# Gate in the output weights, two additions, and a norm moved to ScalarE in the mixing stage of a gated attention block

**Profile.** The page is one execution under the profiler, slowest core; times in us unless marked ns, Lnnn a source line. Parts: engine busy times, 40 slices in busy tenths (PEclk is TensorE's granted clock), DMA queues, the critical chain, the costliest instruction groups (busy, mean ns, idle before and its releaser), DMA issues. The chain is left out here.

```text
span 2406.7 us, 50182 instructions
## 1 busy us (share of the span) xinstructions
PE 1592.8 (66%) x19738; PEld 1163.3 (48%) x19738; DVE 1600.3 (66%) x2853; ACT 837.0 (35%) x1773; POOL 755.0 (31%) x694
## 2 busy tenths in 40 slices
PE   3788888822726999999699999657777610051610
PEld 1454555412725888888477777435555400041410
DVE  3788888827981323332187777689999789993035
ACT  0566666611212222222077777422222100030300
POOL 0255445530001111111133333055555200455446
PEclk8888889955865555555599999855555555586865
DMA  7343344389656434432255555155555210040478
GB/s 109 108 155 134 132 167 153 124 159 207 151 154 158 120 100 116 125 107 67 68 132 127 125 125 128 35 170 178 181 181 182 87 35 0 0 115 26 115 194 254
DMA packets 507831, 300.95 MB, mean 125 GB/s; under 512 B 253680, under 2 KB 490384, under 8 KB 507088
## 3 DMA queue, kind: packets, MB, share of 16 engines
q1 hardware_dynamic: 471632, 260.48, 39.4%
q0 software_dynamic: 8416, 21.28, 3.1%
q10 hardware_dynamic: 27552, 16.00, 3.1%
HBM read 184.91 MB, written 112.72 MB: 124 GB/s over the span
## 5 line engine op out<-in xcount | busy, mean ns | idle before, releaser
L449 DVE SCALAR_TENSOR_TENSOR acc<-proj,cw,acc 128x512 f32<-128x512 f32 x288 | 271.1, 942 | 58.3 <-ACT acc L413 50.2
L516 PE MATMUL pP<-hT,wqkv 128*128 128x512 f32 x384 | 218.0, 697 | 66.4 <-ACT acc L413 52.1
L1201 POOL TENSOR_TENSOR sq<-br 128x1024 f32<-128x1024 f32 x64 | 121.2, 1894 | 245.9 <-DMA ht<-hT_d 245.9
L951 DVE TENSOR_TENSOR state<-state,pSt 128x256 f32<-128x256 f32 x128 | 53.9, 421 | 149.3 <-PE pSt L1038 149.3
L916 POOL TENSOR_TENSOR mhalf<-mp,parity 128x256 f32<-128x256 f32 x64 | 39.3, 614 | 348.4 <-PE pU L1014 348.4
L803 PE MATMUL pf<-vwin,band 128*96 128x88 f32 x512 | 79.1, 333 | 93.6 <-DMA band<-taps_d 93.6
L516 PEld LDWEIGHTS pP<-hT,wqkv 128*128 128x128 f32 x384 | 75.1, 217 | 133.8 <-ACT acc L413 57.8
L1408 POOL TENSOR_TENSOR pr<-br,weight 128x1024 f32<-128x1024 f32 x64 | 123.7, 1932 | 51.3 <-DMA br<-qkv_d 51.0
L1515 PE MATMUL pW<-wo,oT 128*128 128x256 f32 x256 | 130.3, 664 | 0.4 <-ACT oT L1425 0.3
L1257 PE MATMUL pM<-bT,w1b 128*128 128x512 f32 x256 | 125.5, 612 | 0.0
L1485 DVE TENSOR_REDUCE mix<-pr 128x256 f32<-128x1024 f32 x64 | 122.8, 1919 | 3.6 <-POOL pr L1408 3.6
(11 more groups left out here) (230 smaller groups left out, 4417.0 us busy)
## 6 DMA issues: line engine op xcount, KB each, us to landing
br<-qkv_d SPq DMA_DIRECT2D x256, 128.0 KB, 2.6
qkv_d<-tm SPq DMA_DIRECT2D x48, 512.0 KB, 3.0
qk_d<-sil SPq DMA_DIRECT2D x32, 512.0 KB, 3.9
kv<-qkv_d SPq DMA_DIRECT2D x128, 128.0 KB, 3.1
br<-fir_d SPq DMA_DIRECT2D x128, 128.0 KB, 2.8
br<-delta_d SPq DMA_DIRECT2D x128, 128.0 KB, 2.7
xw<-in_x SPq DMA_DIRECT2D x16, 512.0 KB, 4.7
hT_d<-hT SPq DMA_DIRECT2D x16, 512.0 KB, 3.9
```

The lines of the kernel that those rows point to most:

```text
L449: dve.scalar_tensor_tensor(acc[:, m % 2, :], proj[:, m, at:at + WIN], cw[:, m, tap:tap + 1], acc[:, m % 2, :], ALU.mult, ALU.add).then_inc ...
L516: i = pe.matmul(pP[:, m % 2, :], wqkv[:, k, m // 2, (m % 2) * P:(m % 2 + 1) * P], hT[:, t % 2, k, :], start=(k == 0), stop=(k == KT - 1))
L951: dve.tensor_tensor(then, now, pS[:, n, :, 0:2 * D], ALU.add).then_inc(s_st[n].sem, 1)
L1201: pool.tensor_tensor(sq[:, t % 4, :, :], groups(t % 4), groups(t % 4), ALU.mult).then_inc(s_sq.sem, 1)
```

**Timings so far.**

| | before |
|---|---|
| median of 3 runs | 2401.98 us (2401.87 to 2407.66) |
| the profiled execution, its own time | 2408.79 us |
| span in the profile | 2406.7 us |
| PE / DVE / ACT / POOL busy | 66% / 66% / 35% / 31% |
| stretch 1750 to 1800 us, in the mixing stage: PE busy | 39.62 of 50 us |
| the same: DVE / ACT / POOL busy | 48.66 / 13.26 / 25.48 us |
| the same: granted PE clock, DMA share, GB/s | 0.50, 0.59, 182 |

**Computes.**

```python
mod = (_silu(L0_c) @ L0_wmod).reshape(L0_c.shape[0], 6, 1, -1)
sa, ca, ga, sb, cb, gb = (mod[:, 0], mod[:, 1], mod[:, 2], mod[:, 3], mod[:, 4], mod[:, 5])
ga = (2 * (ga >= 0) - 1) * jnp.maximum(jnp.abs(ga), 0.25)    # gb likewise
h = _layernorm(x) * (1 + ca) + sa
# in _L0_attn_ref, behind projections, convolutions, delta rule and gate weights w:
o = sum((w[..., i:i + 1] * branches[i] for i in range(4)))
o = o * jax.lax.rsqrt((o * o).mean(-1, keepdims=True) + 1e-05) * onorm_w
attn = o.reshape(b, l, NH * DV) @ Wo
x = x + ga * attn
h = _layernorm(x) * (1 + cb) + sb
# ffn: gate logits of h, eight Sinkhorn turns, top tokens of each expert, expert matmuls, scatter
x = x + gb * _L0_ffn_ref(h, ...)
```

**Patch.** The gate `ga` is multiplied into four copies of the output weights, one per sequence. The four weighted branches are summed by two VectorE additions in place of one strided reduction. The residual is added straight from PSUM on VectorE, where GpSimd did it in a step of its own. The second norm, without its modulation, is one ScalarE pass with a scale and a bias per token; its modulation `(1 + cb)`, `sb` is applied per channel as scale and bias of the eviction behind the transpose, which becomes two evictions of 128 columns each, in the mixing stage and in the routing stage. The first stage makes these two vectors by channel and no longer as broadcast rows.

```diff
@@ modulation
-            for w in range(2):
+            for n, w in enumerate((0, 1, 3, 4)):
...
-            for n in range(2 * B):
...
+            for b in range(B):
...
+                for n, w in enumerate((2, 5)):
...
@@ mix, on_pool
-                if (t := turn(u, 6, T)) is not None:
-                    after(pool, s_ga, t)
-                    landed(pool, s_xt, t)
-                    pool.tensor_tensor(x2[:, t % 4, :], x2[:, t % 4, :], xt[:, t % 4, :], ALU.add).then_inc(s_x2.sem, 1)
@@ mix, on_act
-                    act.activation(h2T[:, t % 2, :, :].rearrange("p k t -> p (k t)"), pH2[:, t % 2, 0:C], ACT.Copy).then_inc(s_eh.sem, 1)
+                    for k in range(KT):
+                        i = act.activation(h2T[:, t % 2, k, :], pH2[:, t % 2, k * P:(k + 1) * P], ACT.Identity,
+                                           bias=K.scT2[:, t // TPB, 0, k:k + 1], scale=K.scT2[:, t // TPB, 1, k:k + 1])
+                    i.then_inc(s_eh.sem, 1)
+                if (t := turn(u, 8, T)) is not None:
+                    after(act, s_nb, t)
+                    after(act, s_th, t, 4)
+                    slot_free(act, s_h2o, t)
+                    act.activation(h2[:, t % 4, :], x2[:, t % 4, :], ACT.Identity, bias=nb[:, t % 4:t % 4 + 1],
+                                   scale=mv[:, t % 4, 1:2]).then_inc(s_h.sem, 1)
@@ mix, on_dve
+            for b in range(B):
+                dve.tensor_tensor(wob[:, b, :, :], wo[:, :, :], K.rows[:, 0, b, :].unsqueeze(1).broadcast_to([P, KT, C]),
+                                  ALU.mult).then_inc(s_wo.sem, 1)
...
-                    dve.scalar_tensor_tensor(h2[:, s, :], x2[:, s, :], mv[:, s, 0:1], K.row(2, t), ALU.subtract, ALU.mult).then_inc(s_n.sem, 1)
...
-                    dve.scalar_tensor_tensor(h2[:, s, :], h2[:, s, :], mv[:, s, 1:2], K.row(1, t), ALU.mult, ALU.add).then_inc(s_h.sem, 1)
+                    dve.scalar_tensor_tensor(nb[:, s:s + 1], mv[:, s, 0:1], -1.0, mv[:, s, 1:2], ALU.mult, ALU.mult).then_inc(s_nb.sem, 1)
...
-                    dve.tensor_tensor(x2[:, s, :], pW[:, t % 2, 0:C], K.row(0, t), ALU.mult).then_inc(s_ga.sem, 1)
+                    landed(dve, s_xt, t)
+                    dve.tensor_tensor(x2[:, s, :], pW[:, t % 2, 0:C], xt[:, s, :], ALU.add).then_inc(s_x2.sem, 1)
...
+                    dve.tensor_tensor(two[:, t % 2, :, :], pr[:, s, 0:2, :], pr[:, s, 2:4, :], ALU.add).then_inc(s_tw.sem, 1)
                     after(dve, s_on, t, 4)
-                    dve.tensor_reduce(mixed[:, s, :], pr[:, s, :, :].rearrange("p n c -> p c n"), AX, ALU.add).then_inc(s_mx.sem, 1)
+                    after(dve, s_tw, t)
+                    dve.tensor_tensor(mixed[:, s, :], two[:, t % 2, 0, :], two[:, t % 2, 1, :], ALU.add).then_inc(s_mx.sem, 1)
@@ mix, on_pe
-                        i = pe.matmul(pW[:, t % 2, 0:C], oT[:, t % 2, k, :], wo[:, k, :], start=(k == 0), stop=(k == KT - 1))
+                        i = pe.matmul(pW[:, t % 2, 0:C], oT[:, t % 2, k, :], wob[:, t // TPB, k, :], start=(k == 0), stop=(k == KT - 1))
@@ route, on_act
-                    act.activation(hgT[:, t % 4, :], pT8[:, t % 2, 0:C], ACT.Copy).then_inc(s_ev.sem, 1)
+                    for k in range(KT):
+                        i = act.activation(hgT[:, t % 4, k * P:(k + 1) * P], pT8[:, t % 2, k * P:(k + 1) * P], ACT.Identity,
+                                           bias=K.scT2[:, b, 0, k:k + 1], scale=K.scT2[:, b, 1, k:k + 1])
+                    i.then_inc(s_ev.sem, 1)
```

More of the change, by code:

```diff
@@ L148, in modulation @@
         tapz = K.sb(st, "tapz", [P, KT, CH * STRIP])
-        pcol = K.ps(st, "pcol", [P, 2, KT, B])
+        pcol = K.ps(st, "pcol", [P, 4, KT, B])
         prow = K.ps(st, "prow", [P, 2, 512])
@@ L152, in modulation @@
         s_tapb, s_tapz, s_const, s_zero = p.sig(), p.sig(), p.sig(1, 1 + 2 * B), p.sig(1, 2)
-        s_silu, s_rep, s_col, s_cole = p.sig(), p.sig(), p.sig(), p.sig(1, 2)
-        s_row, s_rowe, s_sg, s_ab, s_rfin = p.sig(2 * B), p.sig(2 * B), p.sig(1, 4), p.sig(1, 2), p.sig(1, 3)
+        s_silu, s_rep, s_col, s_cole = p.sig(), p.sig(), p.sig(), p.sig(1, 4)
+        s_row, s_rowe, s_sg, s_ab, s_rfin = p.sig(B), p.sig(B), p.sig(1, 4), p.sig(1, 2), p.sig(1, 2)
         def on_sp():
@@ L193, in on_pe @@
             pe.wait_ge(s_silu.sem, s_silu.at(0))
-            for w in range(2):
+            for n, w in enumerate((0, 1, 3, 4)):
                 for m in range(KT):
                     for k in range(KT):
-                        i = pe.matmul(pcol[:, w, m, :], wmod[:, k, w * C + m * P:w * C + (m + 1) * P], cs[:, k, :],
+                        i = pe.matmul(pcol[:, n, m, :], wmod[:, k, w * C + m * P:w * C + (m + 1) * P], cs[:, k, :],
                                       start=(k == 0), stop=(k == KT - 1))
@@ L200, in on_pe @@
             pe.wait_ge(s_rep.sem, s_rep.at(0))
-            for n in range(2 * B):
[L202 to L207, removed]
+            for b in range(B):
+                if b >= 2:
+                    pe.wait_ge(s_rowe.sem, s_rowe.at(b - 2))
+                for n, w in enumerate((2, 5)):
+                    for k in range(KT):
+                        i = pe.matmul(prow[:, b % 2, n * C:(n + 1) * C], crep[:, k, b, :], wmod[:, k, w * C:(w + 1) * C],
+                                      start=(k == 0), stop=(k == KT - 1))
                 i.then_inc(s_row.sem, 1)
@@ L214, in on_dve @@
             dve.wait_ge(s_col.sem, s_col.at(0))
[L215 to L224, removed]
+            for n, x in enumerate((K.scT, K.scT2)):
+                for w in range(2):
+                    dve.tensor_scalar(x[:, :, w, :], pcol[:, 2 * n + w, :, :].rearrange("p m b -> p b m"),
+                                      float(w), None, ALU.add).then_inc(s_cole.sem, 1)
+            for b in range(B):
+                dve.wait_ge(s_row.sem, s_row.at(b))
+                dve.tensor_copy(K.rows[:, :, b, :],
+                                prow[:, b % 2, :].rearrange("p (r c) -> p r c", r=2)).then_inc(s_rowe.sem, 1)
+            dve.wait_ge(s_rowe.sem, s_rowe.at(B - 1))
+            for n, r in enumerate((0, 1)):
                 dve.tensor_scalar(sgn[:, n, :, :], K.rows[:, r, :, :], 0.0, 2.0, ALU.is_ge, ALU.mult).then_inc(s_sg.sem, 1)
@@ L232, in on_dve @@
             dve.wait_ge(s_ab.sem, s_ab.at(0))
-            for n, r in enumerate((0, 3)):
+            for n, r in enumerate((0, 1)):
                 dve.scalar_tensor_tensor(K.rows[:, r, :, :].rearrange("p b c -> p (b c)"),
@@ L237, in on_dve @@
                                          ALU.subtract, ALU.mult).then_inc(s_rfin.sem, 1)
-            dve.tensor_scalar(K.rows[:, 2, :, :], K.rows[:, 2, :, :], 1.0, None, ALU.add).then_inc(s_rfin.sem, 1)
             dve.wait_ge(s_cole.sem, s_cole.at(0))
@@ L1344, in mix @@
         wo = K.sb(st, "wo", [P, KT, C])
+        wob = K.sb(st, "wob", [P, B, KT, C])
         gw = K.sb(st, "gw", [P, KT, NE])
@@ L1348, in mix @@
         pr = K.sb(st, "pr", [P, 4, NBR, C])
+        two = K.sb(st, "two", [P, 2, 2, C])
         mixed = K.sb(st, "mix", [P, 4, C])
@@ L1356, in mix @@
         mv = K.sb(st, "mv", [P, 4, 2])
+        nb = K.sb(st, "nb", [P, 4])
         h2 = K.sb(st, "h2", [P, 4, C])
@@ L1364, in mix @@
         p = K.signals.stage()
-        s_w, s_wo = p.dma(1, 2), p.sig()
+        s_w, s_wo = p.dma(1, 2), p.sig(1, 1 + B)
         s_ld, s_xt, s_x2o, s_h2o = p.ring(T, NBR), p.ring(T), p.ring(T), p.ring(T)
-        s_pr, s_mx, s_ms, s_r, s_rt, s_rc, s_on = (p.sig(T), p.sig(T), p.sig(T), p.sig(T, 2), p.sig(T), p.sig(T), p.sig(T))
-        s_to, s_eo, s_wm, s_ga, s_x2, s_b, s_sr = (p.sig(T), p.sig(T), p.sig(T), p.sig(T), p.sig(T), p.sig(T, 3), p.sig(T))
-        s_ri, s_n, s_h, s_th, s_eh, s_gm, s_g = (p.sig(T), p.sig(T), p.sig(T), p.sig(T), p.sig(T), p.sig(T), p.sig(T))
+        s_pr, s_tw, s_mx, s_ms, s_r, s_rt, s_rc, s_on = (p.sig(T), p.sig(T), p.sig(T), p.sig(T), p.sig(T, 2), p.sig(T), p.sig(T), p.sig(T))
+        s_to, s_eo, s_wm, s_x2, s_b, s_sr = p.sig(T), p.sig(T), p.sig(T), p.sig(T), p.sig(T, 3), p.sig(T)
+        s_ri, s_nb, s_h, s_th, s_eh, s_gm, s_g = (p.sig(T), p.sig(T), p.sig(T), p.sig(T), p.sig(T), p.sig(T), p.sig(T))
         def after(e, s, t, n=0):
@@ L1406, in on_pool @@
                     landed(pool, s_ld, t)
-                    after(pool, s_mx, t, 4)
+                    after(pool, s_tw, t, 4)
                     pool.tensor_tensor(pr[:, s, :, :].rearrange("p n (h d) -> p n h d", h=H),
@@ L1436, in on_dve @@
             dve.tensor_scalar(wo[:, :, :], wo[:, :, :], K.onorm[:, 0:1], None, ALU.mult).then_inc(s_wo.sem, 1)
+            dve.wait_ge(s_wo.sem, s_wo.at(0, 1))
+            for b in range(B):
+                dve.tensor_tensor(wob[:, b, :, :], wo[:, :, :], K.rows[:, 0, b, :].unsqueeze(1).broadcast_to([P, KT, C]),
+                                  ALU.mult).then_inc(s_wo.sem, 1)
             for u in range(T + 10):
@@ L1466, in on_dve @@
                     after(dve, s_ri, t)
```

(24 more changed lines are left out.)

**Estimate beforehand.** VectorE looked like the mixing stage's limit, with TensorE close behind. 2402 - 22 + 6 - 4 = about 2382 us, with a little added to the gain for a higher clock: predicted 2379, range 2335 to 2396.

**Outcome.** New time over old: 1.0295, so slower.

The changed kernel took 2474.86 us (median of 4 runs, 2472.13 to 2480.02) where the kernel before took 2404.22 us (4 runs): a ratio of 1.0295, 95% interval 1.027 to 1.032. The profiled execution took 2480.02 us, its span is 2478.0 us.

What follows compares the result with a forecast made beforehand.

Steps and rivals of the forecast that it cites:

- 22 us saved in mixing: Mixing stage: the turn falls from 5.08 to 4.7 us, 64 times 0.35 is 22 us saved.
- 4 in the first stage: First stage: half the row broadcasts, 4 us saved, allowed as a guess.
- 6 given back in routing: Routing stage: the split eviction costs its second half, 32 turns that are not hidden, about 6 us.
- The price: Split eviction: two halves between 0.47 and 0.95 us, taken as about 0.6, or 0.2 us more.
- a chance to gain: Mixing: TensorE leaves its granted 0.50, turns of about 4 us, a time near 2335 us; one in five.
- the hidden half: Routing: only the second half, 32 turns, was taken as not hidden and charged, about 6 us.
- 1.5 us less per turn: Mixing, VectorE: reduction of 1.92 us out, two additions in, two 256-wide passes out; about 1.5 us per turn goes.
- TensorE's 0.55 us of waiting: Mixing: of a 5.08 us turn TensorE waits 0.55 us for VectorE; only this can be had.
- The slower side: Halves near 0.47 us each, output matmul delayed, mixing turns stay 5.1 us, routing adds 15 us: about 2417; slower 0.08.

**Why the prediction was wrong.**

The forecast was 2379 us, 22 us saved in mixing, 4 in the first stage and 6 given back in routing; the kernel took 2475 us, 71 us more than the kernel before.

**The main cause: the split eviction in the routing stage keeps TensorE at half clock.** There, four matmuls wait in every turn for ScalarE to evict the transposed tokens, and little overlaps. In the kernel before, the wait is 0.47 us of a turn of 2.97 us; after a few turns the granted clock goes from 0.50 to 1.00 and turns to 1.97 us. With the eviction in two passes with scale and bias, the wait is 0.90 us, the clock stays at 0.50 and turns at 3.40 us. Put alone into the kernel before, these two passes took it from 2406 to 2481 us, which is the whole loss; with one plain pass in their place, in this stage alone, the changed kernel took 2398 us. Two transposes whose result nobody reads, put into the wait of the changed kernel with the eviction as long as ever, brought the clock to 1.00 and the time to 2415 us. So the clock is worth about 60 us and the longer eviction about 16. Letting each half release its own matmuls cut the wait to 0.64 us only; the clock stayed at 0.50, and the kernel took 2457 us. Where between these waits the clock begins to rise stays open.

**The step that failed in routing.** The forecast took 32 turns on the path, 0.2 us more in each. Three things were wrong. The price: the pair took 0.81 us in place of 0.38, so 0.43 more; the forecast had bounded it by 0.47 and 0.95 us and took 0.6. The clock: the trace of before showed it rising within this stage, matmuls of a turn from 2.07 to 1.13 us, and the forecast added its 0.2 us as if the clock would rise all the same, without a reason; it thought of the clock in the mixing stage alone, as a chance to gain. And the hidden half: the first 32 turns had run under the second top-k search and ended 6.8 us ahead of it; at 3.40 us each they last longer, and VectorE waited 37.9 us for TensorE to come to the transpose of the found indices. Of the loss, 37 us arose there and 41 us in the second 32 turns and behind.

The price could have been had. The Trainium skill, "ScalarE: Activation LUTs", section "What ACT_TABLE_LOAD costs", gives 186 ns and 0.833 ns per element for a pass with immediate operands, 93 ns more for each operand given per partition, and an overlap of 93 ns. By that page two passes of 128 with both operands come to an estimate of 0.87 us; the trace has 453 ns for one and 0.81 us for the pair, so it agrees within a tenth.

**The step that failed in mixing.** The forecast said that VectorE would get out of the way, with 1.5 us less per turn, and that TensorE's 0.55 us of waiting for it could be had, less 0.2 us for the split eviction. Neither came. TensorE's wait for VectorE fell from 0.57 to 0.31 us a turn on the mean, and its wait for the eviction rose from 0.47 to 0.90, so that the two together became longer. What the turns did gain is TensorE's own work: it was busy for 37.55 of 50 us where it had been for 39.62, at a granted clock of 0.55 in place of 0.50. That made 8.2 us between the first and the last transpose of a norm, of which 3.1 us went at the start of the stage and 4.4 behind the last transpose. The loss at the start goes with the four weighted copies of the output weights, 4.23 us of VectorE's time, which the forecast put at nothing. In all, the stage took 347.1 us in place of 347.9, and 339.8 to 346.0 in three more kernels with the same code of it: 1 to 8 us gained and not 22.

The eviction was not the limit: with plain evictions in both stages TensorE waited 0.47 us for it again, but 0.60 us for VectorE, and the kernel took 2399 us against 2398 with a plain one in routing alone. VectorE had not got out of the way. While GpSimd weights the branches (1.93 us per tile), VectorE's additions stand still: one of 0.42 us took up to 2.18 us, the scaling of the first norm, 0.41 us alone, up to 2.15.

```profile
1758.43 1.93 POOL L1406 TENSOR_TENSOR pr<-br,weight 128x1024 f32<-128x1024 f32 x1 [1.92 <-DMA br<-qkv_d]
...
1758.55 2.09 DVE L1494 TENSOR_TENSOR mix<-two 128x256 f32<-128x256 f32 x1
```

The strided reduction did not: 1.88 to 1.93 us in each of 64 turns in the kernel before, where GpSimd's pass ran beside it. The change took out the one long operation that GpSimd's pass could hide under. With the reduction put back where the two additions stood, the kernel went from 2399 to 2391 us, though the reduction is 0.8 us longer. That points to the sign, but the intervals of the two touch (0.9945 to 0.9982 and 0.9914 to 0.9948 of the kernel before), and 26 us had been expected of it; what takes the rest, the later loads of the branches being the candidate, stays open.

On this the Trainium skill, "SBUF — State Buffer", section "Who interferes with whom", says that VectorE and GpSimd share one pair of ports under an exclusive lock, that an addition with both inputs in SBUF takes part in it, and that `tensor_reduce` on this chip never does. The trace agrees: 2.09 us for an addition of 0.42 us begun 0.12 us behind a pass of GpSimd, and no reduction that was held.

**What was right.** The first stage, with half the row broadcasts, became 4.0 us shorter (the next stage's first transfer at 44.33 us against 48.36); the forecast had called its 4 us a guess, so the hit is luck. The slower side, at 2417 us, was named with a cause that held in part: an eviction of about 0.47 us a half that holds routing, but without the clock. Its other half, that the second norm on ScalarE would delay the output matmul, did not come: TensorE waited for that eviction 2.5 us in 48 turns.

**What to carry to other kernels.**

Before a wait inside a TensorE loop is lengthened, look whether the granted clock rises within that loop: what is at stake is then the clock of the whole loop, here 60 us, and not the length of the wait, here 16. A stage that is hidden needs its spare time counted before work is put into it. And before a long VectorE operation is replaced by shorter ones, look which engine runs beside it and whether the new ones stand still beside that engine.

**What the runs showed of the hardware that was not expected.**

A kernel became 60 us faster by work that nobody reads: two transposes per turn in TensorE's wait took the granted clock from 0.50 to 1.00, matmuls of a turn from 2.08 to 1.13 us. Once risen the clock stayed, though TensorE then waited 0.82 us in every turn of 2.39. And a VectorE operation on four elements a partition took 1.90 us beside GpSimd's pass, where it takes 0.16 us without it.
